# A recommender tower: an eleventh table by matmuls, four-tile products, row numbers in PSUM, a compact last unit

## The diff under test

Table 25 joins the tables looked up by matmuls, so 15 tables are gathered. Products take one sample at a time, 27 columns wide, in four column tiles of 32. VectorE reads the row numbers from a PSUM copy. `gram` holds one 27-wide block for each of four runs of samples, and is stored in two DMAs a unit. The last unit has a compact layout of its own, a DRAM buffer for each half, stores on ScalarE's queue and loads on SyncE's and GpSimd's. The sums have three buffers in place of two. Tables are staged in eight buffers, loaded over two queues. The step lists change accordingly.

```diff
-HOT = (0, 5, 9, 10, 11, 13, 17, 18, 19, 22)
+HOT = (0, 5, 9, 10, 11, 13, 17, 18, 19, 22, 25)
-TILES, EACH = 2, 2
-RUNS = TILES * EACH
+RUNS = 4
+TILE = P // RUNS
-GQ = 8
+GQ = 16
-QB = 4
+STAGES = 8
+SB = 3
-EVEN = "t L5 g0 g1 L6 g2 g3 T0 L7 D T1 L8 H4 H5 T2 W L9 H6".split()
-ODD = "t L0 g0 g1 L1 g2 g3 T0 L2 H0 T1 L3 H1 H2 T2 L4 H3".split()
+EVEN = "t L5 g0 L6 g1 L7 T0 L8 D T1 L9 H4 H5 T2 W L10 H6".split()
+ODD = "t L0 g0 L1 g1 T0 L2 H0 T1 L3 H1 H2 T2 L4 H3".split()
-LAST = "H0 t H1 g0 g1 H2 g2 g3 H3 T0 H4 H5 T1 W H6 T2 X0 X1 X2 X3".split()
-AFTER = "t g0 g1 g2 g3 X4 X5 X6".split()
+LAST = "t g0 g1 H0 T0 H1 T1 H2 T2 H3".split()
+AFTER = "t g0 g1 H4 H5 W X0 X1 X2 X3 H6 X4 X5 X6".split()
...
-        sums = ps("sums", [P, 2, 2 * UNIT])
-        quads = ps("quads", [P, QB, GQ, P // TILES])
+        sums = ps("sums", [P, SB, 2 * UNIT])
+        quads = ps("quads", [P, GB, GQ, TILE])
+        numbers = ps("numbers", [P, 2 * UNIT])
...
+        def store_products(eng, into, products, stored):
+            into = into.rearrange("(p w) s -> p w s", w=WIDE)
+            eng.dma_start(into[:, 0:NF, :], products).then_inc(stored, 16)
+            eng.dma_start(into[:, NF:WIDE, :], products[:, 0:CIRCLE, :]).then_inc(stored, 16)
+
+        def load_last(eng, a, c, runs, loaded):
+            for run in runs:
+                eng.dma_start(last_z[a][0:ZP, c, run, :], pairs_of(last_scratch[a], run, c)).then_inc(loaded, 16)
...
-                for run in range(RUNS):
-                    for n0, n1, w0, w1_, m0 in STORES:
-                        sp.dma_start(block_of(u, run)[n0:n1, w0:w1_, :],
-                                     products_of(run)[n0:n1, m0:m0 + w1_ - w0, :]).then_inc(gram_stored, 16)
+                store_products(sp, scratch[u % 2], gram[:, :, :], gram_stored)
...
+            pool.wait_ge(first_half_stored, 32)
+            pool.wait_ge(sum_ready, sum_no["H", NU - 2, O1 - 1] + 1)
+            for c in range(ZCH):
+                load_last(pool, 0, c, (2, 3), first_half_loaded[1])
+            pool.wait_ge(last_stored, 32)
+            for c in range(ZCH):
+                load_last(pool, 1, c, (2, 3), last_z_loaded[1][c])
...
                 for i in range(GQ):
-                    g = b * GQ + i
-                    for t in range(TILES):
-                        first = t * EACH * RUN + EACH * g
-                        two = feats[:, q, first:first + EACH, :].rearrange("p s f -> p (s f)")
-                        at = t * (P // TILES)
-                        last = nc.tensor.matmul(quads[at:at + GN, n % QB, i, 0:GN], two, two, start=True, stop=True)
+                    for run in range(RUNS):
+                        one = feats[:, q, run * RUN + b * GQ + i, :]
+                        last = nc.tensor.matmul(quads[run * TILE:run * TILE + NF, b, i, 0:NF], one, one,
+                                                start=True, stop=True)
                 last.then_inc(quads_ready, 1)
...
                         hot_ids[0:TP, t, :].unsqueeze(1).to_broadcast([TP, HC, UNIT]),
-                        row_number[0:TP, c2 * HC:(c2 + 1) * HC].unsqueeze(2).to_broadcast([TP, HC, UNIT]),
+                        numbers[0:TP, c2 * HC:(c2 + 1) * HC].unsqueeze(2).to_broadcast([TP, HC, UNIT]),
                         ALU.is_equal).then_inc(onehot_ready, 1)
```

More of the change, by code:

```diff
@@ L97, in dlrm @@
     NSUM = O1 + O2 + 1
-    assert D == P and (O1, O2) == (4, 2) and NHOT == 10 and NB == 4 and GB == 4
+    assert D == P and (O1, O2) == (4, 2) and NHOT == 11 and NB == 4 and GB == 2
     NCH = 8
@@ L148, in dlrm @@
         turned = ps("turned", [P, 2, PB, P])
-        sums = ps("sums", [P, 2, 2 * UNIT])
-        quads = ps("quads", [P, QB, GQ, P // TILES])
-        last_sums = [quads[:, h, 0:2, :].rearrange("p g c -> p (g c)") for h in range(O1)]
+        sums = ps("sums", [P, SB, 2 * UNIT])
+        quads = ps("quads", [P, GB, GQ, TILE])
+        numbers = ps("numbers", [P, 2 * UNIT])
+        last_gram = [gram[:, :, :].rearrange("p c s -> p (c s)")[:, a * NF * RUN:(a + 1) * NF * RUN].rearrange(
+            "p (c s) -> p c s", s=RUN) for a in range(2)]
+        last_z = [z[:, :, :, :].rearrange("p c r s -> p (c r s)")[:, a * ZCH * SUB:(a + 1) * ZCH * SUB].rearrange(
+            "p (c r s) -> p c r s", c=ZCH, r=RUNS) for a in range(2)]
+        last_sums = [quads[:, h, 0:SUB // TILE, :].rearrange("p g c -> p (g c)") for h in range(2)]
+        last_sums += [turned[:, h, 0, :] for h in range(2)]
         ident_zero, ident_ready, rownum_ready = sem("ident_zero"), sem("ident_ready"), sem("rownum_ready")
+        numbers_ready = sem("numbers_ready")
         quads_clear, ones_ready = sem("quads_clear"), sem("ones_ready")
@@ L169, in dlrm @@
         gram_stored, z_loaded = sem("gram_stored"), sem("z_loaded")
-        first_half_stored, first_half_loaded = sem("first_half_stored"), sem("first_half_loaded")
-        last_stored = [sem("last_stored0"), sem("last_stored1")]
-        last_z_loaded = [sem(f"last_z_loaded{c}") for c in range(ZCH)]
+        first_half_stored = sem("first_half_stored")
+        first_half_loaded = [sem("first_half_loaded_s"), sem("first_half_loaded_p")]
+        last_stored = sem("last_stored")
+        last_z_loaded = [[sem(f"last_z_loaded_{q}{c}") for c in range(ZCH)] for q in "sp"]
@@ L173, in dlrm, with raw @@
         last_ready, last_taken = sem("last_ready"), sem("last_taken")
         out_stored = sem("out_stored")
[L176 to L181, removed]
+        def raw(t):
+            slot = t % STAGES
+            if slot < STAGES - 2:
+                flat, at = feats[0:TP, 2:4, :, :].rearrange("p a s f -> p (a s f)"), slot
@@ L182, in stage, with load_table @@
             else:
-                flat, at = h1[0:TP, :, :].rearrange("p c n -> p (c n)"), 0
+                flat, at = (gram if slot == STAGES - 1 else h1)[0:TP, :, :].rearrange("p c n -> p (c n)"), 0
             return flat[:, at * NCH * D:(at + 1) * NCH * D]
+        def load_table(eng, t):
+            if t >= STAGES:
+                eng.wait_ge(hot_ready, t - STAGES + 1)
+            of = tables[HOT[t]].rearrange("(p c) d -> p (c d)", c=NCH)
+            eng.dma_start(raw(t)[0:SPLIT, :], of[0:SPLIT, :]).then_inc(staged[t], 16)
+            eng.dma_start(raw(t)[SPLIT:TP, :], of[SPLIT:TP, :]).then_inc(staged[t], 16)
@@ new lines, in pairs_of @@
+        def pairs_of(products, run, c):
+            at = run * TILE * WIDE + c * ZN * (WIDE + 1) + 1
+            return products[at:at + ZN * (WIDE + 1), :].rearrange("(n w) s -> w n s", n=ZN)[0:CIRCLE, :, :]
+        def store_products(eng, into, products, stored):
+            into = into.rearrange("(p w) s -> p w s", w=WIDE)
+            eng.dma_start(into[:, 0:NF, :], products).then_inc(stored, 16)
+            eng.dma_start(into[:, NF:WIDE, :], products[:, 0:CIRCLE, :]).then_inc(stored, 16)
@@ L194, in load_hot_ids @@
             def load_hot_ids(u, part):
+                t0, t1 = PARTS[part]
                 if u > 0:
[L197 to L200, removed]
+                    sp.wait_ge(onehot_ready, 2 * lookup_no["L", u - 1, t1 - 1] + 2)
+                sp.dma_start(hot_ids[:, t0:t1, :],
+                             ids_by_table[t0:t1, u * UNIT:(u + 1) * UNIT].unsqueeze(0).to_broadcast([P, t1 - t0, UNIT])
+                             ).then_inc(hot_ids_loaded[part], 16)
             def load_dense(u):
@@ L207, in load_dense @@
                              dense_by_dim[:, u * UNIT:(u + 1) * UNIT]).then_inc(dense_loaded[u % 2], 16)
[L209 to L220, removed]
-            def store(u):
-                sp.wait_ge(quads_taken[0], (2 * u + 2) * GB // 2)
-                sp.wait_ge(quads_taken[1], (2 * u + 2) * GB // 2)
-                for run in range(RUNS):
-                    for n0, n1, w0, w1_, m0 in STORES:
-                        sp.dma_start(block_of(u, run)[n0:n1, w0:w1_, :],
-                                     products_of(run)[n0:n1, m0:m0 + w1_ - w0, :]).then_inc(gram_stored, 16)
+            def store(u):
+                sp.wait_ge(quads_taken[0], 2 * u + 2)
+                sp.wait_ge(quads_taken[1], 2 * u + 2)
+                store_products(sp, scratch[u % 2], gram[:, :, :], gram_stored)
             def load(u):
-                sp.wait_ge(gram_stored, 16 * RUNS * len(STORES) * (u + 1))
+                sp.wait_ge(gram_stored, 32 * (u + 1))
                 if u > 0:
@@ L236, in load @@
                     for run in range(RUNS):
[L237 to L254, removed]
+                        sp.dma_start(z[0:ZP, c, run, :], pairs_of(scratch[u % 2], run, c)).then_inc(z_loaded, 16)
             sp.dma_start(all_ids[:, 0:1, :], ids[:, 0:1, :]).then_inc(first_ids_loaded, 16)
             load_hot_ids(0, 0)
-            load_table(0)
-            load_table(1)
+            load_table(sp, 0)
+            load_table(sp, 2)
             sp.dma_start(all_ids[:, 1:NS, :], ids[:, 1:NS, :]).then_inc(ids_loaded, 16)
-            load_table(2)
-            load_table(3)
```

(115 more changed lines are left out.)

45 lines of the change are left out of this document (20 added, 25 removed).

## What the kernel has to compute

```python
# 2048 samples, 26 tables of 1000, 1250, 12500 or 125000 rows, D = 128, float32
e = jnp.stack([tbl_0[ids[:, 0]], ..., tbl_25[ids[:, 25]]], axis=1)      # 2048 x 26 x 128
combined = concatenate([dense[:, None, :], e], axis=1)                  # 2048 x 27 x 128
inter = einsum('bnd,bmd->bnm', combined, combined)[:, TRIU_I, TRIU_J]   # 351 pairs a sample
h = concatenate([dense, inter, dense], axis=1)                          # 2048 x 607
h = maximum(h @ W_top1 + b_top1, 0)                                     # 512
h = maximum(h @ W_top2 + b_top2, 0)                                     # 256
y = h @ W_top3                                                          # 2048 x 1
```

## The kernel as it stood

| what | value |
|---|---|
| time, median of 3 runs | 432.77 us (432.23 to 435.44) |
| the profiled execution: its time, its span | 434.29 us, 432.4 us |
| TensorE busy | 354.6 us, 82% |
| GpSimd busy | 294.5 us, 68% |
| VectorE, ScalarE busy | 227.1 us, 186.4 us |
| GpSimd idle before gathers, for nothing that the profile shows | 77.4 us |
| TensorE idle before transposes, waiting for gathered rows | 11.4 us |
| TensorE idle before the first layer, waiting for z | 19.6 us |
| mean granted TensorE clock | 0.932 of full speed |

### Its profile

The page is one execution under the profiler, slowest core; times in us unless marked ns, Lnnn a source line. Parts: engine busy times, 40 slices in busy tenths (PEclk is TensorE's granted clock), DMA queues, the critical chain, the costliest instruction groups (busy, mean ns, idle before and its releaser), DMA issues.

```text
span 432.4 us, 9450 instructions
## 1 busy us (share of the span) xinstructions
PE 354.6 (82%) x4052; PEld 330.2 (76%) x4052; DVE 227.1 (53%) x219; ACT 186.4 (43%) x267; POOL 294.5 (68%) x263
## 2 busy tenths in 40 slices
PE   0376669998989997998979998999899993953826
PEld 0366659997979997998969998999799992843816
DVE  1579978893665556573637465847484730100100
ACT  1248315564545454544435555454545460340302
POOL 6888888787888777878778777878777777400000
PEclk9998969999999999899989999999999996895966
DMA  4999982735662538332853335344535242130010
GB/s 77 264 227 244 197 129 61 116 100 89 114 156 70 86 102 156 84 84 79 89 158 80 100 77 159 87 105 83 152 88 104 62 123 77 42 37 11 17 29 6
DMA packets 45576, 44.56 MB, mean 103 GB/s; under 512 B 26559, under 2 KB 38463, under 8 KB 45536
## 3 DMA queue, kind: packets, MB, share of 16 engines
q1 hardware_dynamic: 37344, 27.18, 33.6%
q0 software_dynamic: 8192, 16.79, 13.4%
HBM read 38.29 MB, written 5.65 MB: 102 GB/s over the span
## 4 chain that ended last, share of the span: by engine, by line
POOL 54%; PE 15%; issue 15%; SPq 9%; DMA 5%; DVE 0%; ACT 0%
POOL rows L328 54%; SPq L248 4%; PE sums L393 4%; PE quads L376 3%; SPq L242 2%; PE sums L354 2%; PE sums L356 2%; SPq L237 2%; DMA rows<-table,all_ids 2%; DMA z<-gram_scratch 2%; PE turned L342 1%; PE sums L385 1%; SPq L227 1%; DMA gram_scratch<-gram 1%; PE sums L404 1%
## 5 line engine op out<-in xcount | busy, mean ns | idle before, releaser
L328 POOL DMA_INDIRECT rows<-table,all_ids x256 | 293.7, 1147 | 79.0 <-issue 77.4
L501 DVE TENSOR_TENSOR onehot<-hot_ids,row_number 125x1024 fp32r<-125x1024 int32 x160 | 188.8, 1223 | 86.3 <-PE sums L356 57.3
L354 PE MATMUL sums<-onehot,hot_hi 125*128 125x256 f32 x640 | 170.6, 302 | 31.6 <-DVE onehot L501 31.5
L356 PE MATMUL sums<-onehot,hot_lo 125*128 125x256 f32 x640 | 163.2, 291 | 0.0
L354 PEld LDWEIGHTS sums<-onehot,hot_hi 125*128 125x128 f32 x640 | 126.0, 197 | 35.4 <-issue 33.3
L356 PEld LDWEIGHTS sums<-onehot,hot_lo 125*128 125x128 f32 x640 | 126.9, 198 | 0.0
L554 ACT ACTIVATE feats<-sums 128x256 f32<-128x256 f32 x80 | 54.9, 686 | 87.5 <-PE sums L356 87.4
L541 ACT ACTIVATE feats<-turned 128x512 f32<-128x512 f32 x64 | 78.6, 1228 | 22.5 <-PE turned L342 21.7
L393 PE MATMUL sums<-z,w 117*128 117x256 f32 (+1 forms) x192 | 48.4, 393 | 19.6 <-DMA z<-gram_scratch 19.6
L376 PE MATMUL quads<-feats 128*54 128x54 f32 x2048 | 58.2, 215 | 1.3 <-ACT feats L541 1.3
L376 PEld LDWEIGHTS quads<-feats 128*54 128x54 f32 x2048 | 54.2, 130 | 6.1 <-ACT feats L541 1.5
(11 more groups left out here) (37 smaller groups left out, 77.7 us busy)
## 6 DMA issues: line engine op xcount, KB each, us to landing
hot_ids<-ids_by_table SPq DMA_DIRECT2D x16, 640.0 KB, 10.7
rows<-table,all_ids POOLq DMA_INDIRECT x256, 3.8
feats<-table SPq DMA_DIRECT2D x6, 448.0 KB
gram_scratch<-gram SPq DMA_DIRECT2D x28, 91.0 KB
z<-gram_scratch SPq DMA_DIRECT2D x84, 29.2 KB
gram<-table SPq DMA_DIRECT2D x3, 448.0 KB
gram_scratch<-gram SPq DMA_DIRECT2D x28, 42.2 KB
gram_scratch<-gram SPq DMA_DIRECT2D x28, 39.0 KB
```

What stands on the lines that cost most here:

```text
L328: nc.gpsimd.indirect_dma_start(out=rows[:, j % 2, f, :], out_offset=None, in_=tables[t], in_offset=bass.IndirectOffsetOnAxis(ap=all_ids[:, ...
L354: nc.tensor.matmul(sums[:, n % 2, 0:UNIT], hot_hi[0:TP, t, chunk, :], pick, start=(chunk == 0), stop=False)
L356: last = nc.tensor.matmul(sums[:, n % 2, 0:UNIT], hot_lo[0:TP, t, chunk, :], pick, start=False, stop=(chunk == NCH - 1))
L501: nc.vector.tensor_tensor(onehot[0:TP, (2 * m + c2) % OB, :, :], hot_ids[0:TP, t, :].unsqueeze(1).to_broadcast([TP, HC, UNIT]), row_number ...
```

## A guess before measuring

With gathers faster, TensorE was to become the limit, its work near 357 us. The sum was 432.8 + 16 - 13 - 9 - 10 - 11 - 3 = 403 us; predicted 402 us, 380 to 440.

## Timing with the edit

Slower: a run takes 17.3% more time than it did.

The changed kernel takes 516.14 us in the median (504.83 to 517.41), the kernel before 432.5 us (430.53 to 435.44). The ratio is 1.173, with a 95% interval of 1.157 to 1.190; it goes by the two fastest runs, 504.83 and 510.62 us, since the others fell in a slower state of the chip. The profiled execution is the one of 504.83 us, with a span of 503.0 us.

What follows compares the result with a forecast made beforehand.

Steps and rivals of the forecast that it cites:

- the idle time that the forecast meant to remove: Around TensorE's stream: gathers' waits, about 11 us, gone; last unit's end 9 us shorter, the half before it perhaps 10.
- TensorE's work thus stays near 357 us: TensorE's work: eight more lookups add 16 us, narrower products save 13 us, from 354.6 us before.
- the products, forecast at 45 us: Product matmuls on TensorE: 4096 records at about 11 ns each, 45 us instead of 58, saving 13 us.
- The strongest way to the other side: Products: a record keeps 28 ns whatever its width, 4096 take 115 us, time about 470 us; slower by over 1%: 0.15.
- Gathers: GpSimd's row gathers: 16 fewer, each falling from 1147 towards 940 ns, 240 ending near 300 us instead of 372.
- The end: Last product copy to last z block: 8 us instead of 16.9, saving 9; the half before it perhaps 10.
- The start: Table loading at the kernel's start: two loading queues may give 3 us.

## Afterwards

### Why the prediction was wrong

The forecast was 402 us (380 to 440), faster than the 432.5 us before; measured were 516 us in the median and 504.8 in the fastest run, the profiled one.

**The main cause.** TensorE ran out of instructions. They come in DMA packets of 16 KB, 49 of them instead of 32, and while a broadcast of 640 or 768 KB of row ids is under way, 10 to 13 us, they are held up: in the changed kernel none started between 3 us after the issue of a broadcast and 1.4 us before its landing, but for one while the tables were still loading. Before the change the stock at hand lasted through a broadcast. With twice the product records it ran out in ten of the 14 broadcasts after the first unit's, for 5.3 to 9.6 us each; with the shorter waits it cost 80.5 us, where the kernel before had none. Each stop of over 1 us falls at the end of a block of 256 instructions, and each of the ten long ones ends 2.2 to 2.6 us after the next packet starts, which it does within 1 us before the broadcast lands.

With the ids broadcast only once, and nothing else changed, these waits fell to 10.6 us and the kernel took 420.0 us instead of 505. The two profiled executions differ by 84.8 us of span: 69.9 us less waiting for instructions, and 16.3 us less TensorE busy time (373.3 to 357.0 us), as the mean granted clock rose from 0.877 to 0.951; the two terms overshoot by 1.4 us. With the ids kept but sent in pieces of 128 KB, the waits were 13.4 us, the time 452 us.

Against the kernel before, TensorE's span grew by 70.6 us (432.4 to 503.0): 80.5 us of waiting for instructions, 18.7 us more busy time, 11.0 us more waiting for one-hots and split tables at the start, less 29.3 us of waiting for z and 11.4 us for gathered rows, which makes 69.5. So the idle time that the forecast meant to remove did go, and more came in by a way that it did not have.

The Trainium skill ("Runtime: NRT & Kernel Launch", "Instruction fetch mechanics") says that instructions are fetched by DMA in blocks of 16 KiB, 256 instructions, one block ahead, at a cost that is mostly hidden. The trace agrees on the block (0.80 MB in 49 packets, stops of over 1 us only at the end of a block of 256 instructions) and not on the cost (80.5 us in view). The same skill ("DMA: Bandwidth & Descriptors", "Queues, rings and completion order") says that a DMA engine takes turns between its queues, packet by packet. By that rule an instruction packet would wait only for the packets whose turn comes before; how long those are no run here shows, and what was measured is that none began for over 7 us.

**The step that failed.** The forecast said "TensorE's work thus stays near 357 us" and took the time from the sum of that work, with idle time only where operands were late. What it put at nothing, without a reason, is waiting for instructions: 80.5 us. The page before showed the queue that carries them (32 packets, 0.52 MB), and the forecast doubled the product records without asking when the added packets could arrive. With most of these waits gone the kernel took 420.0 us and not yet 402: 10.6 us of them were left, and the start lost 11 us where it was to give 3.

The work itself was near the forecast, in part by luck: with ids broadcast once, TensorE was busy for 357.0 us. But the products, forecast at 45 us, took 53.5 there, and the layers and transposes made up for it without having been in the sum (the first layer's matmuls on z 44.2 us instead of 48.4, the transposes 38.8 instead of 40.5).

**The strongest way to the other side.** It named the right spot, the doubled product records, with the wrong mechanism: a record was to keep its 28 ns whatever its width, for a time of 470 us. Measured were 54.5 us for 4096 records, 13.3 ns each, against a forecast of 11 ns and 28.4 before (58.2 us for 2048). The 28 ns do appear when only the moving side is halved: with each 54-column product of the kernel before cut into two of 27 columns on the same 54-column weights, products were busy 120.3 us, 29 ns a record. With half of the products of the changed kernel left out, so that two tiles hold 27-column weights, 2048 records took 35.0 us, 17 ns each. So the narrower weights brought most of the gain, and the four tiles the rest.

**Gathers.** They were to fall from 1147 towards 940 ns and GpSimd to end well ahead: 959 ns, and 216 us of idle time on GpSimd, most of it waiting for TensorE. The reason holds too: in the kernel before, the gathers that ran beside a one-hot comparison took 1210 ns on the mean and the others 949, and in the changed kernel those beside one took 949. This was right, and worth little by itself: TensorE's waits for gathered rows, 11.4 us, went as forecast.

**The end.** From the last product copy to the landing of the last z load 8 us were to pass instead of 16.9. The copy ended at 484.8 us, the last load was issued by 493.7 and landed at 495.1: 10.3 us. TensorE, at work on the unit before, waited for no z at all, where it had waited 29.3 us; the forecast had put the gain, both halves of the last unit together, at 19. This was right in its mechanism, and TensorE gained more than was forecast.

**The start.** It was to give 3 us and lost time. The first unit's last lookup was copied at 82.6 us, instead of 54.6 for ten tables before, because VectorE makes the one-hot of the table after next, which waits for a lookup, ahead of the next table's split, which the next lookup needs. With the old order put back the last lookup was copied at 61.7 us, but the time was 502.6 us, since 11.7 us more of waiting for instructions took the gain. So the start is a loss that the sum lacked (11.0 us of TensorE's waits), and not the main cause: with it in place and the ids broadcast once, the kernel was still 3% faster than the one before (420.0 and 433.1 us, one run each).

What stays open: on which DMA engine, and by what order, an instruction packet is held behind a broadcast. The runs show that it waits, and that small pieces let it through. Also open is why 33.5 us of such waits remained when half of the products were left out (438.5 us): that kernel has as many product records as the one before, which had no such wait, but half of its broadcasts are of 768 KB in place of 640, and its order of steps is the new one; the two were not told apart.

### What to carry to other kernels

Count instructions as well as busy time when a change trades a few wide operations for many narrow ones, and look at when their packets can arrive. An idle TensorE put down to "issue" in the midst of like instructions, ending when a large transfer lands, was here a fetch held up, and may be so elsewhere: look at the instruction queue in that stretch. Sending the transfer in small pieces helped here; placing it away from bursts of short instructions was not tried. Here the cost came twice, once as idle time and once as the lower clock after it.

### What the runs showed of the hardware

- A broadcast of 768 KB, issued at 231.15 us and landed at 242.84, held up instruction packets: one started at 234.05, none from 235 to 242.2 us, and TensorE stood 5.73 us. The same bytes in pieces of 128 KB cost at most 1.8 us at a time.
- TensorE's stops of over 1 us for instructions, 15 in the changed kernel and 35 in the experiments, all began at the same place in a block of 256 instructions; the ten longest in the changed kernel ended 2.2 to 2.6 us after the start of the next 16 KB packet.
- TensorE's clock fell to 0.50 of full speed after the ten stops of over 5 us; over the stretch from 80 to 370 us without broadcasts it was 1.00.
- A product record on 27-column weights took 13.3 ns in four tiles (54.5 us for 4096) and 17 ns in two (35.0 us for 2048); on 54-column weights in two tiles it took 28 to 29 ns, whether 54 or 27 columns were streamed (58.2 us for 2048 records, 120.3 us for 4096).
- The one-hot comparison took as long with the row numbers in PSUM as in SBUF (1218 and 1223 ns), while a gather that ran beside it took 949 ns instead of 1210.
